# A macaron transformer block: keys and queries projected transposed and placed by 0/1 matmuls, with later query chunks prepared inside the attention loop

**Profiler page.** One profiled execution on the slowest core, in us unless ns is written; L12 is line 12 of the kernel. 1 busy time (PEld: TensorE's weight loads), 2 busy tenths in 40 slices (PEclk: granted clock), 3 DMA queues, 4 the chain that ended last, 5 costly groups with the idle time before them and its releaser, 6 DMA issues.

```text
span 803.1 us, 17974 instructions
## 1 busy us (share of the span) xinstructions
PE 740.2 (92%) x6952; PEld 262.9 (33%) x6953; DVE 742.2 (92%) x977; ACT 621.9 (77%) x1144; POOL 240.3 (30%) x498
## 2 busy tenths in 40 slices
PE   4986768999999999999999999999999999998982
PEld 2673542122222222222222222222222222233562
DVE  6898999899999999999999999999999999975483
ACT  1221764399999999999999999999999999996520
POOL 2633530122233222232323332232332222434121
PEclk9998866599999999999999999999999999999996
DMA  4000000000000000000000000000000000000000
GB/s 112 1 1 1 0 1 0 1 4 3 4 4 4 4 4 4 5 4 20 5 3 4 4 4 4 5 17 4 3 6 6 6 5 20 5 6 5 4 27 27
DMA packets 18385, 6.92 MB, mean 9 GB/s; under 512 B 12288, under 2 KB 17280, under 8 KB 18304
## 3 DMA queue, kind: packets, MB, share of 16 engines
q1 hardware_dynamic: 7760, 4.31, 1.9%
q0 software_dynamic: 8192, 0.85, 0.9%
q10 hardware_dynamic: 2352, 0.66, 0.5%
HBM read 3.02 MB, written 1.15 MB: 5 GB/s over the span
## 4 chain that ended last, share of the span: by engine, by line
DVE 64%; PE 21%; issue 8%; POOL 3%; ACT 2%; DMA 1%; DVEq 0%; POOLq 0%; SPq 0%; ACTq 0%
DVE mh L725 58%; PE ps L1094 7%; PE ps L1081 5%; PE ps L1066 3%; PE ps L936 1%; PE ps L1029 1%; PE ps L1041 1%; DMA X<-in_L_attn_x_dram 1%; PE ps L998 1%; POOL XB L358 1%; DVE top L733 1%; POOL rs L354 1%; DVE ring L676 1%; ACT QT L888 0%; POOL Vx L367 0%
## 5 line engine op out<-in xcount | busy, mean ns | idle before, releaser
L902 ACT ACTIVATE ring<-ps 128x512 f32<-128x512 f32 x1024 | 551.2, 599 | 54.8 <-PE ps L1081 36.5
L725 DVE TENSOR_REDUCE mh<-ps 128x2 f32<-128x1024 f32 x512 | 584.5, 1217 | 5.6 <-PE ps L1066 5.5
L1094 PE MATMUL ps<-ring,Vx 128*32 128x256 f32 x4096 | 329.8, 394 | 0.2
L1081 PE MATMUL ps<-QT,KT 51*128 51x512 bf16 x1024 | 216.4, 391 | 1.0
L1066 PE MATMUL ps<-KT,QT 48*128 48x512 bf16 x1024 | 210.3, 394 | 4.2 <-DVE mh L725 4.1
L1094 PEld LDWEIGHTS ps<-ring,Vx 128*32 128x32 f32 x4096 | 81.0, 108 | 159.9 <-ACT ring L902 140.8
L1081 PEld LDWEIGHTS ps<-QT,KT 51*128 51x128 bf16 x1024 | 53.4, 92 | 223.7 <-ACT ring L902 206.8
L448 POOL DMA_DIRECT2D terms<-outT x80 | 42.1, 532 | 234.9 <-ACT outT L910 217.2
L437 POOL DMA_DIRECT2D QT<-mrow x128 | 72.6, 572 | 41.0 <-DVE mrow L742 40.3
L1066 PEld LDWEIGHTS ps<-KT,QT 48*128 48x128 bf16 x1024 | 50.1, 94 | 54.5 <-DVE mh L725 18.3
L425 POOL TENSOR_TENSOR mp<-zeros,top 128x8 bf16<-128x8 f32 x32 | 6.4, 199 | 171.8 <-DVE top L733 171.8
(11 more groups left out here) (110 smaller groups left out, 374.2 us busy)
## 6 DMA issues: line engine op xcount, KB each, us to landing
QT<-mrow SPq DMA_DIRECT2D x128, 0.8 KB
QT<-mrow POOLq DMA_DIRECT2D x128, 0.8 KB, 1.7
terms<-outT SPq DMA_DIRECT2D x80, 8.0 KB
terms<-outT POOLq DMA_DIRECT2D x80, 8.0 KB, 1.7
out_dram<-X SPq DMA_DIRECT2D x4, 256.0 KB, 2.3
dense<-outT POOLq DMA_DIRECT2D x48, 1.0 KB, 1.5
dense<-outT SPq DMA_DIRECT2D x48, 1.0 KB
terms<-recip_bounce SPq DMA_DIRECT2D x3, 256.0 KB, 3.1
```

Source lines behind the costliest of these rows:

```text
L725: v.tensor_reduce(mh[:, n // A_STEP % 2, :, q, kb], ps[:, bank:bank + 2, :], AX.X, ALU.max)\
L902: a.activation(ring[:, n % PRING, :], ps[:, EXP[n % C_EXP], :], ACT.Exp, scale=SCALE).then_inc(p_ready, 1)
L1081: t.matmul(ps[:, EXP[n % C_EXP], :], KT[rows, j, kt * P:(kt + 1) * P], QT[rows, j, c * CS:(c + 1) * CS], start=True, stop=True).then_inc(b ...
L1094: mm = t.matmul(ps[r:r + 32, PO, 0:QH], Vx[:, kt, col:col + 32], ring[:, (2 * n + h) % PRING, half * QH:(half + 1) * QH], start=(kt == 0), ...
```

**Old kernel.**

- time, median of 3: 804.67 us (803.98 to 807.34)
- profiled execution: 804.96 us, span 803.1 us
- busy: TensorE 740.2, VectorE 742.2, ScalarE 621.9, GpSimd 240.3 us
- chain that ended last: VectorE 64%, of which the row maximum (L725) 58%; TensorE 21%
- VectorE busy in 60 to 80, 80 to 100, 100 to 120 us: 17.84, 19.71, 19.04 us
- granted TensorE clock in 100 to 120, 140 to 160, 170 to 700 us: 0.71, 0.50, 1.00
- VectorE, ScalarE, TensorE busy in 760 to 780 us: 18.81, 4.13, 17.93 us

**Computes.**

```python
x = x + 0.5 * ffn(layernorm(x))       # x: (1, 2048, 128) f32
x = x + attn(layernorm(x))            # 16 heads of width 8
x = x + 0.5 * ffn(layernorm(x))
# ffn: h = gelu(x @ ternary(W_fc).T); h = layernorm(h, ln_w, ln_b); h @ ternary(W_proj).T
# ternary(W): sign(W/g) * min(round(|W/g|), 1), g = mean|W| + 1e-6
# attn: q, k, v = x @ w.T + b; q, k = v*cos + rotate_half(v)*sin
#       softmax(q k^T / sqrt(8)) v over all 2048 keys, then @ wo.T + bo
```

**Modification.**

- Keys and queries are projected transposed: `unit` multiplies the weights (and a copy with the two halves of each head exchanged, `WQK`) with the transposed tokens. VectorE adds the bias and multiplies with a transposed table of cosines or sines, and sums the two (`turned_half`, `turned_sum`); three bf16 parts are cut by ScalarE and VectorE. Matmuls with a 0/1 matrix (`place`) bring the parts to the rows of `QT` and `KT`, and ScalarE copies them there (`put`).
- Only the four chunks of K and the first chunk of Q go this way. Later chunks of Q are kept in SBUF by ScalarE (`keep`), rotated and cut by GpSimd during the first groups of the loop (`q_piece`), and brought to `QT` by DMA over DRAM (`q_bounce`, `q_scatter`).
- In both feed-forwards the squares run on ScalarE; VectorE keeps their sums. The loops of the first one are unrolled, and the setup has separate semaphores in place of a common chain.
- When the row maxima are through, the exponentials use five PSUM banks in place of three (`exp_bank`); two value tiles are taken together, and the late normalization's scale comes earlier on GpSimd.

```diff
@@ (constants)
+WIDE_FROM = (2 * (UNITS - LEAD) + 3) // 4 * 4
+WIDE = 5
+QK_SEQ = ("K0", "Q0", "K1", "K2", "K3")
+UNIT_SEQ = ("K0", "Q0", "K1", "Q1", "K2", "Q2", "K3", "Q3")
...
+        def exp_bank(n):
+
+            if n < WIDE_FROM:
+                return EXP[n % C_EXP]
+            i = (n - WIDE_FROM) % WIDE
+            return EXP[(WIDE_FROM + i) % C_EXP] if i < C_EXP else A0 + i - 1
@@ sync
+            def q_bounce(c):
+
+                sp.wait_ge(q_step, 7 * c)
+                sp.dma_start(q_dram[c - 1], q_cut[:, :, :]).then_inc(q_out, 16)
...
+                c = g // Q_STEPS
+                if 1 <= c < NC:
+                    if g % Q_STEPS == 0:
+                        q_bounce(c)
+                    else:
+                        q_scatter(c, Q_DMAS // 2 * (g % Q_STEPS - 1))
@@ gpsimd
+                if piece == 0:
+                    pool.wait_ge(unit_kept, 2 * c)
+                    g.tensor_tensor(a, a, cosine, ALU.mult).then_inc(q_step, 1)
+                    g.tensor_tensor(b, b, sine, ALU.mult).then_inc(q_step, 1)
+                elif piece == 1:
+                    pool.wait_ge(q_step, done + 2)
...
+                    g.tensor_tensor(q_cut[:, 0, :], a, b, ALU.add).then_inc(q_step, 1)
+                    g.tensor_tensor(a, a, b, ALU.add).then_inc(q_step, 1)
...
             for i in range(NG):
+                if i == NG - 1:
+                    for c in range(NC - 1):
+                        ln_scale(2, c, c)
...
+                c = i // Q_STEPS
+                if c + 1 < NC:
+                    q_piece(c + 1, i % Q_STEPS)
@@ vector
-                v.tensor_tensor(sq[:, k, :], hid[:, k, :], hid[:, k, :], ALU.mult)
...
+            def turned_half(x, k):
...
+                v.scalar_tensor_tensor(turn[:, s % 2, k, :], ps[:, u % UNIT_BANKS, :], biasT[:, n, k:k + 1],
+                                       rope[:, k, c * CS:(c + 1) * CS], ALU.add, ALU.mult).then_inc(unit_turned, 1)
+
+            def turned_sum(x):
...
+                v.tensor_tensor(turn[:, s % 2, 0, :], turn[:, s % 2, 0, :], turn[:, s % 2, 1, :], ALU.add)\
+                    .then_inc(whole, 1)
...
+            turned_half("K3", 1)
+            turned_sum("K3")
 
             def row_max(n):
...
             for n in range(UNITS):
                 row_max(n)
+                if n == 1:
+                    rest("K2")
+                if n == 2:
+                    last_part("K2")
@@ scalar
+            def square(n, k):
+                act.wait_ge(h_ready, n * KH + k + 1)
+                if n and k == 0:
+                    act.wait_ge(sq_ready, n)
+                a.activation(sq[:, k, :], hid[:, k, :], ACT.Square).then_inc(s_ready, 1)
...
+            def put(x, par, half):
+
+                c, first = int(x[1]), 4 * half + par
+                act.wait_ge(placed, 2 * PLACE_SEQ.index((x, par)) + half + 1)
+                at = ps[:, PLACE + 2 * half:PLACE + 2 * half + 2, :]
+                if x[0] == "K":
+                    a.activation(KT[:, first:first + 3:2, c * CS:(c + 1) * CS], at, ACT.Identity, bias=k_ones[:, 3:4])\
+                        .then_inc(place_ev, 1)
@@ tensor
-                                           terms[:, n, i, 4 * e + 2 * j:4 * e + 2 * j + 2, :]
-                                           .rearrange("p h r -> p (h r)"), identb[:, :])
...
+            def unit(x, k):
...
+                t.matmul(ps[:, u % UNIT_BANKS, :], WQK[:, n, k, :], XT[:, c % 2, :], start=True, stop=True)\
+                    .then_inc(unit_ready, 1)
...
+                for p in range(3):
+                    for g in range(2 * half, 2 * half + 2):
+                        last = t.matmul(ps[:, PLACE + g, :], place[32 * g:32 * (g + 1), n, p, par, :],
+                                        parts[s % PARTS][32 * g:32 * (g + 1), p, :], start=(p == 0), stop=(p == 2))
+                last.then_inc(placed, 1)
...
+                    if g == 1 and u == 0:
+                        pe.wait_ge(place_ev, 2 * len(PLACE_SEQ))
+                    if c and j == 0 and u == 0:
+                        for part in range(2):
+                            pe.wait_ge(q_in[part][c - 1], 16 * Q_DMAS)
```

More of the change, by code:

```diff
@@ L182, in macaron @@
         wo_n = sb("wo_n", [P, D])
+        x0_in = sem("x0_in")
         x_in = sem("x_in")
@@ L187, in macaron @@
         wf_in = sem("wf_in")
+        wp_in = sem("wp_in")
+        rope_in = sem("rope_in")
         ident0 = sem("ident0")
+        made = sem("made")
         consts = sem("consts")
-        setup_v = sem("setup_v")
-        setup_p = sem("setup_p")
+        abs_sum = sem("abs_sum")
+        abs_all = sem("abs_all")
+        gam_ready = sem("gam_ready")
+        below_ready = sem("below_ready")
+        tern_ready = sem("tern_ready")
+        tern_turned = sem("tern_turned")
+        act_setup = sem("act_setup")
+        fold_in = sem("fold_in")
+        folded = sem("folded")
+        w_turned = sem("w_turned")
+        wbar_ready = sem("wbar_ready")
+        WpC_ready = sem("WpC_ready")
+        w_ready = sem("w_ready")
         ln_mv = sem("ln_mv")
@@ L205, in macaron @@
         x1_ready = sem("x1_ready")
+        x2_ready = sem("x2_ready")
         xb_ready = sem("xb_ready")
-        qkv_ready = sem("qkv_ready")
-        qk_ev = sem("qk_ev")
-        q_step = sem("q_step")
[L210 to L215, removed]
+        x2_bias = sem("x2_bias")
+        v_set = sem("v_set")
+        unit_ready = sem("unit_ready")
+        unit_turned = sem("unit_turned")
+        unit_kept = sem("unit_kept")
+        v_ready = sem("v_ready")
+        v_free = sem("v_free")
+        whole = sem("whole")
+        cut0 = sem("cut0")
+        rest_ready = sem("rest_ready")
+        cut1 = sem("cut1")
+        cut2 = sem("cut2")
+        placed = sem("placed")
+        place_ev = sem("place_ev")
+        q_step = sem("q_step")
+        q_out = sem("q_out")
+        q_in = [[sem(f"q_in{h}_{c}") for c in range(1, NC)] for h in range(2)]
         m_in = [[sem(f"m_in{h}_{j}") for j in range(PAIRS)] for h in range(2)]
@@ L302, in spread, with q_scatter @@
                 sp.dma_start(OD[:, c % 2, 1, :], whole.unsqueeze(1).broadcast_to([NH, HD, CS])).then_inc(rec_in, 16)
+            def q_bounce(c):
+                sp.wait_ge(q_step, 7 * c)
+                sp.dma_start(q_dram[c - 1], q_cut[:, :, :]).then_inc(q_out, 16)
+            def q_scatter(c, first):
+                sp.wait_ge(q_out, 16 * c)
+                for r in range(first, first + Q_DMAS // 2):
+                    to, at = q_slots(0, c, r)
+                    sp.dma_start(to, at).then_inc(q_in[0][c - 1], 16)
             rows(0)
@@ L332, in _ @@
             g.memset(identb[:, :], 0.0)
+            g.memset(place[:, :, :, :, :], 0.0)
             g.memset(mp[:, :, :], 0.0).then_inc(ident0, 1)
@@ L401, in _, with bias_rows @@
-            with pool.Fori(0, NC - 1) as c:
-                project_chunk(c, True)
-            project_chunk(NC - 1, False)
+            pool.wait_ge(wbar_ready, 2)
+            residual(0, 0)
+            g.memset(Vx[:, :, :], 1.0).then_inc(v_set, 1)
+            for c in range(NC):
+                hidden_scale(0, c)
+                if c + 1 < NC:
+                    residual(0, c + 1)
+                ln_scale(1, c, c)
+            def bias_rows(c):
+                g.tensor_tensor(chunk(X2, c), chunk(X1, c),
+                                biasB[:, 3, :].unsqueeze(1).broadcast_to([P, CT, D]), ALU.add).then_inc(x2_bias, 1)
@@ L405, in _, with q_scatter @@
+            def q_scatter(c, first):
+                pool.wait_ge(q_out, 16 * c)
+                for r in range(first, first + Q_DMAS // 2):
+                    to, at = q_slots(1, c, r)
+                    g.dma_start(to, at).then_inc(q_in[1][c - 1], 16)
             MSTEPS = 4
@@ L528, in _, with abs_rows, ternary @@
-            link(last)
+            natural = (wfc_n[:, :, :].rearrange("p k d -> p (k d)"), wpj_n[:, :])
+            def abs_rows(n):
+                dve.wait_ge((wf_in, wp_in)[n], 16)
+                v.tensor_reduce(asum[:, n:n + 1], natural[n], AX.X, ALU.add, apply_absolute_value=True)\
+                    .then_inc(abs_sum, 1)
+            def ternary(n):
+                one = slice(n, n + 1)
+                dve.wait_ge(abs_all, n + 1)
+                v.tensor_scalar(gam[:, one], ps[:, MB, n:n + 1], 1.0 / (H * D), ABS_EPS, ALU.mult, ALU.add)\
+                    .then_inc(gam_ready, 1)
+                dve.wait_ge(gam_ready, 2 * n + 1)
+                v.tensor_scalar(thr[:, one], gam[:, one], 0.5, None, ALU.mult)
+                v.tensor_scalar(nthr[:, one], gam[:, one], -0.5, None, ALU.mult).then_inc(gam_ready, 1)
+                dve.wait_ge(gam_ready, 2 * n + 2)
+                v.tensor_scalar(below[:, n, :], natural[n], nthr[:, one], None, ALU.is_lt).then_inc(below_ready, 1)
+                dve.wait_ge(below_ready, n + 1)
+                v.scalar_tensor_tensor(tern[:, n, :], natural[n], thr[:, one], below[:, n, :],
```

(294 more changed lines are left out.)

695 lines of the change are left out of this document (287 added, 408 removed).

**Estimate beforehand.** The prediction took VectorE's row maximum to bound the main loop, about 589 us left unchanged. Its terms were 804.7 - 34 (earlier first maximum) + 3 (first two groups) - 4 (drain) - 5 (last feed-forward) = 765 us, range 748 to 783.

**After the run.** Faster: a run takes 3.4% less time than it did.

The changed kernel takes 778.08 us (median of 4, 777.1 to 778.59); the kernel before, timed beside it, 804.33 us. The ratio is 0.9663 (95% interval 0.9643 to 0.9683): 26 us less. The profiled execution has a span of 776.6 us, against 803.1 us.

A forecast was written before the change was run, and what follows sets the result against it.

The forecast's parts named there:

- The first maximum at 91 us: Ahead of the loop: the first row maximum, put at 124.8 us, was to come 34 us earlier, at about 91 us.
- about 40 us less to do: VectorE ahead of the loop: 12 us of squares and most of 44 us of rotation and cutting go, 19 us replace them.
- the allowance of 6 us for waits in the new chain: Ahead of the loop: ScalarE copies and placing matmuls waste some of about 40 us less VectorE work, so 34 us count.
- The squares: Sixteen squares leave VectorE in each feed-forward: 12 us in the first; minus 5 us in the last, only partly on its path.
- 3 us for late passes and placements in the first two groups: First two groups of the loop: passes and late placements moved into them add 3 us back.
- Drain and last feed-forward: After the last maximum: earlier normalization scale and five banks give minus 4 us; sixteen squares off VectorE give minus 5 us.
- The feared way to a slower kernel: First 12 groups: GpSimd passes and query transfers delay maxima 4 us a group, 48 us back, 813 us; chance of slower 0.04.

**Why the forecast of 765 us came out at 778 us.**

The main cause of the gain is that VectorE has less to do ahead of the loop. From 13.9 us to the first row maximum it was busy for 96.8 us before and for 55.2 us after, 41.6 us less, and the first maximum came at 93.9 us instead of 121.1 us. Most of this lies between the end of the first feed-forward and the first maximum, a stretch that fell from 56.3 to 20.3 us (VectorE busy 53.5 and 15.9 us). VectorE now turns and cuts four chunks of K and one of Q in 25 passes of about 0.7 us, four of them behind the first maximum, instead of all chunks of both. With the squares put back on VectorE this stretch was again 20.3 us, and with the squares alone moved in the old kernel it was 56.6 us: it belongs to the new projection and not to the squares.

The whole gain of 26 us needs both. With the squares back on VectorE the first maximum still came 18.0 us earlier than in the old kernel, but the first group of maxima took 15.1 us longer, and the kernel took 797.02 us, 8 us less than the old one. With the squares alone moved it was 4.4 us less.

**The first maximum at 91 us: the saving was 27.2 us and not 34; that the time was nearly met is in part luck.** The forecast took 34 us off a first maximum put at 124.8 us. There the chain of waits first comes to the maxima; the first one ran at 121.1 us (timeline of the kernel before):

```profile
121.15 1.23 DVE L725 TENSOR_REDUCE mh<-ps 128x2 f32<-128x1024 f32 x1 [1.13 <-PE ps L1066]
```

So 93.9 us is as near to 91 as it is because the start was taken 3.7 us too late. That VectorE would have about 40 us less to do was right (41.6 us). The part that failed is the allowance of 6 us for waits in the new chain: VectorE's idle time up to the first maximum grew by 14.4 us, from 10.4 to 24.8 us. Little of this is in the chain over ScalarE copies and placing matmuls, where the forecast had put it: in the stretch of the projection VectorE is idle for 4.4 us (before 2.8). Most is in the first feed-forward, 20.4 us against 7.6 us, and 9.8 us there is one wait, to which the forecast gave nothing. VectorE waits for the transposed second weight of the feed-forward (first row, kernel after). In TensorE's queue these transposes stand behind the first matmuls of the feed-forward, which wait for ScalarE's first copy of transposed tokens; and ScalarE had been idle for 6.8 us until the bias loads landed (second row, 10 to 30 us). The first Gelu starts at 21.3 us instead of 17.6 us. No run took this wait away, so what it costs the first maximum is not shown.

```profile
23.39 0.69 DVE L646 CAST early<-ps 128x512 f32<-128x512 bf16 x1 [9.80 <-PE ps L1135]
...
L922 ACT ACTIVATE early<-ones,lnb 128x128 f32<-128x128 f32 x4 | 1.3, 390 | 6.8 <-DMA biasB<-in_L_attn_bo_dram 6.8
```

**The squares: worth 19 us or 4 us, depending on the order around them.** With them back on VectorE the changed kernel took 797.02 us instead of 778.08 us; moved alone in the old kernel they gave 4.4 us, as VectorE waited for the same squares, 11.9 us in the first feed-forward and 9.8 us in the last part. The forecast priced them by their busy time, 12 us and 5 us. The Trainium skill, in "Perfetto Trace Analysis", section "Optimizing Scalar/DVE Operations", says that it may make sense to move work which either engine can do to ScalarE when VectorE is saturated. The two runs agree in direction, but the busy share did not tell the size: VectorE was busy for 43.3 of the 50.9 us of the first feed-forward in the old kernel, where the move gave 4.4 us in all, and for 49.1 of 68.9 us in the new one with the squares back, where it was worth 19 us.

**The step that failed most: 3 us for late passes and placements in the first two groups.** The first group took 35.4 us instead of 19.8 us, and 2.7 us came back up to the regular part of the loop: 12.9 us in place of 3. The 2.7 us need not be the change's, since the old kernel with only the squares moved also took 22.1 us there instead of 24.7. The whole miss of 13.5 us in the spans (26.5 us gained, 40 forecast) is 9.9 us of this term and 6.8 us of the first maximum, less 3.2 us by which the other parts did better than forecast. Fourteen half placings, six 0/1 matmuls each, stand between the sixteen maxima in TensorE's queue. Two of them, one at full clock and one after the granted clock fell, and a pair of halves brought together (start us, duration us, timeline of the kernel after):

```profile
94.61 0.82 PE L1214 MATMUL ps<-early,place 32*128 32x512 bf16 x6 [0.51 <-ACT KT L1019]
...
96.73 1.46 PE L1214 MATMUL ps<-XB,place 32*128 32x512 bf16 x6
...
104.67 1.48 PE L1214 MATMUL ps<-early,place 32*128 32x512 bf16 x12
```

The granted clock was 1.00 in the 20 us ahead of the first maximum, 0.54 as a mean of the first group, and 0.50 (the level of 1.2 GHz) from 100 to 140 us. Leaving eight half placings and their copies out, with the last cast of K ahead of four ScalarE copies, brought the group from 35.2 us (to the end of its last maximum) to 23.0 us and the time to 767.45 us; the earlier cast alone brought it to 30.5 us and 774.54 us. So 4.7 us were the place of one cast in ScalarE's queue and 7.5 us eight placings with their copies. What the half clock alone costs could not be set apart, as no run held the clock up.

**Drain and last feed-forward: right in kind, a little small.** Forecast -4 and -5 us, measured -6.8 and -5.2 us. With only the number of banks put back to three the kernel took 783.06 us and the drain 4.0 us more: these are the banks. The stand of 5.0 us at the late normalization stayed away with three banks too; the other 2.8 us are left for the earlier scale and the value tiles in pairs together.

**The feared way to a slower kernel did not come.** GpSimd's passes and the transfers of the later query chunks were to hold up the rows of maxima in the first 12 groups. The regular part of the loop takes 551.2 us against 551.4 us, with GpSimd busy 203.7 us in it instead of 162.6 us. The loop is bound by VectorE's row maximum (VectorE busy 550.2 of these 551.2 us), and that work stands beside it.

**What to carry to other kernels.**

Price a shortened preparation up to the first instruction of the loop's bounding engine, and read that start from the instruction itself and not from the chain of waits. Then go through the first rounds of the loop queue by queue: work that is pushed behind that instruction stands in the same queues, and here it took back 15.6 of 27.2 us. Less busy time is not less time: in the old order 12.1 us of work taken from VectorE in the first feed-forward left it 11.9 us of waits for the squares there, and the stretch was only 3.0 us shorter. Work that the loop needs only later, such as the later query chunks here, cost nothing on an engine that is off the path.

**What the runs showed of the hardware.**

- The row maximum kept its pace (1214 ns each, 1217 ns before) while GpSimd read and wrote SBUF: in the regular part 41 us more of GpSimd work changed the stage by -0.2 us. The Trainium skill, in "SBUF — State Buffer", section "SBUF: two separate sides", says that only VectorE instructions with two SBUF inputs, or in a two-port mode, share a port with GpSimd; the maxima read PSUM, and this trace agrees.
- At the half clock a half placing, six matmuls over 32 rows and 512 columns on two groups of 32 rows, took 1.46 us, and a pair of halves brought without a wait between them, twelve matmuls on all four groups, 1.48 us (rows above). The second half of such a pair took TensorE almost no time of its own; whether the single halves could be paired too, no run tried.
- TensorE's granted clock stayed at 0.50 (the level of 1.2 GHz) from 130 to 140 us although the trace counts it busy for 9.72 of 10 us there, with pairs of matmuls over 48 rows and single dummy matmuls between them. From 138.4 us the exponentials' matmuls joined, and the clock rose between 140 and 150 us (0.78 as a mean).
